# A four-layer convolutional mixer on one Trainium2 core: displacement weights copied into PSUM bank by bank, and a spectrum stage cut into 64x64 blocks

**Profiler page.** The page is one execution under the profiler, slowest core; times in us unless marked ns, Lnnn a source line. Parts: engine busy times, 40 slices in busy tenths (PEclk is TensorE's granted clock), DMA queues, the critical chain, the costliest instruction groups (busy, mean ns, idle before and its releaser), DMA issues.

```text
span 881.7 us, 8610 instructions
## 1 busy us (share of the span) xinstructions
PE 706.9 (80%) x3350; PEld 392.8 (45%) x3350; DVE 572.6 (65%) x616; ACT 328.1 (37%) x445; POOL 382.4 (43%) x212
## 2 busy tenths in 40 slices
PE   1959256855869599999989899599889988898666
PEld 0655055755867256444333355243443333243222
DVE  6896878994564812610143424479999997962797
ACT  3612760001001144200144311259789958421433
POOL 5610049999344072100023300317998979400260
PEclk9989679998879899999999999899899999998788
DMA  5001125011160452760201710200000000000002
GB/s 169 0 29 30 36 60 87 8 31 36 37 119 1 127 188 102 258 255 1 95 13 75 243 53 0 76 0 0 1 1 1 1 1 1 1 1 1 12 0 95
DMA packets 37292, 49.48 MB, mean 56 GB/s; under 512 B 2300, under 2 KB 25660, under 8 KB 35924
## 3 DMA queue, kind: packets, MB, share of 16 engines
q1 hardware_dynamic: 37252, 48.94, 17.8%
HBM read 28.19 MB, written 10.49 MB: 44 GB/s over the span
## 4 chain that ended last, share of the span: by engine, by line
PE 47%; DVE 27%; POOL 10%; DMA 6%; issue 5%; ACT 4%; SPq 0%; POOLq 0%; DVEq 0%; ACTq 0%
DVE psum L402 13%; PE psum L813 7%; DMA arena<-arena 4%; PE psum L751 4%; PE psum L911 3%; PE psum L784 3%; POOL arena L1885 3%; PE psum L1038 3%; POOL arena L1888 3%; PE psum L1010 3%; PE psum L727 3%; PE psum L897 2%; DVE psum L432 2%; PE psum L1133 2%; PE psum L828 2%
## 5 line engine op out<-in xcount | busy, mean ns | idle before, releaser
L402 DVE SCALAR_TENSOR_TENSOR psum<-arena,psum 128x1024 f32<-128x1024 f32 x120 | 154.6, 1288 | 3.8
L1966 POOL TENSOR_TENSOR arena<-arena 128x1024 f32<-128x1024 f32 x72 | 143.5, 2036 | 11.9 <-ACT arena L1728 11.6
L751 PE MATMUL psum<-arena 128*128 128x128 f32 x800 | 100.4, 288 | 33.6 <-DVE arena L471 26.8
L751 PEld LDWEIGHTS psum<-arena 128*128 128x128 f32 x800 | 94.7, 149 | 39.2 <-DVE arena L471 29.0
L471 DVE TENSOR_TENSOR arena<-arena,psum 128x2048 f32<-128x2048 f32 x32 | 71.2, 2281 | 31.1 <-DMA arena<-arena 11.6
L1728 ACT ACTIVATE arena<-arena 128x1024 f32<-128x1024 f32 x76 | 87.2, 1181 | 4.6 <-POOL arena L1966 4.5
L1010 PE MATMUL psum<-arena 64*64 64x512 f32 x704 | 87.3, 610 | 0.9 <-ACT arena L1772 0.9
L1921 POOL TENSOR_TENSOR arena<-arena 128x512 f32<-128x512 f32 x16 | 20.2, 1264 | 118.2 <-DVE arena L1373 115.3
L813 PE MATMUL psum<-arena 128*128 128x512 f32 x144 | 63.8, 602 | 0.0
L471 POOL TENSOR_TENSOR arena<-arena 128x2048 f32<-128x2048 f32 x12 | 49.6, 4145 | 30.9 <-PE psum L751 18.9
L1645 ACT ACTIVATE arena<-psum 128x512 f32<-128x512 f32 x8 | 4.1, 602 | 128.8 <-PE psum L751 128.8
(11 more groups left out here) (234 smaller groups left out, 1332.2 us busy)
## 6 DMA issues: line engine op xcount, KB each, us to landing
arena<-fc_w_dram SPq DMA_DIRECT2D x10, 1024.0 KB, 11.9
bounce<-arena SPq DMA_DIRECT2D x32, 256.0 KB, 2.0
arena<-bounce SPq DMA_DIRECT2D x32, 256.0 KB, 5.6
arena<-arena SPq DMA_DIRECT2D x8, 620.0 KB
arena<-arena SPq DMA_DIRECT2D x8, 600.0 KB, 10.8
arena<-x_dram SPq DMA_DIRECT2D x4, 512.0 KB, 5.1
out_dram<-arena SPq DMA_DIRECT2D x4, 512.0 KB, 2.6
arena<-sp_w_dram SPq DMA_DIRECT2D x1, 1152.0 KB
```

The lines of the kernel that those rows point to most:

```text
L402: return eng.scalar_tensor_tensor(dst, tap_view(t, a, b), wt, filter_acc, ALU.mult, ALU.add)
L751: m = pe.matmul(psum[:, 4 * hf + xx // 4, xx % 4 * P:(xx % 4 + 1) * P], prods[n % NB][:, xx * P:(xx + 1) * P], ident, start=(first and xx ...
L1966: g.tensor_tensor(dst, dst, tap_tmp(n), ALU.add).then_inc(s_ta, 1)
```

**Old kernel.**

| what | value |
| --- | --- |
| median of 3 runs | 883.49 us (880.99 to 886.13) |
| the profiled execution's own time | 883.47 us |
| its span, first to last instruction | 881.7 us |
| busy share of the span | PE 80%, DVE 65%, POOL 43%, ACT 37% |
| granted clock of PE, mean | 0.928 |
| layer 0, products of both halves | 145.4 to 279.4 us |
| layer 1, spectra, routing and main loop | 426.9 to 499.8 us |

**Reference program.**

```python
samp = (v00 * (1 - wx) + v01 * wx) * (1 - wy) + (v10 * (1 - wx) + v11 * wx) * wy
return jnp.einsum('hwpc,hwp->hwc', samp, m)
```

```python
xf = jnp.fft.rfft2(xp, axes=(1, 2), norm='ortho')
weight = jnp.einsum('bfc,hwf->bhwc', routeing.astype(cw.dtype), cw)
xs = jnp.fft.irfft2(xf * weight, s=(H, W), axes=(1, 2), norm='ortho')
out = xp * spatial_weight + xs
```

**Change tried.** In layer 0:

- Each shifting transfer is cut into one of 48 partitions and one of the remaining 14 or 12.
- A fifth product buffer is added, in space that `Wd` had.
- ACT copies eight of the nine weights of `first_rest` back into PSUM, into banks 4 and 5, as soon as DVE has used the four weights that each bank held. DVE's products at positions 16, 17, 18, 20, 22 and 23 read them there; POOL's three still read SBUF.
- Between the halves ACT copies the results and the second half's weights alternately by banks, so that DVE may begin after the first bank of weights. Which 16 weights go to PSUM changes with it: i = 0, 1, 2 of each j and (3, j = 0). In the first group of the second half i goes 3, 0, 4, 1, 2: it begins with a product of POOL.

In layer 1:

- A spectrum is four 64 x 64 matmuls in place of two of 128 x 128. Bank `half` now holds what comes from partitions `64 * half` on: the block of `f2` in the rows `to == half`, that of `f2s` in the other rows.
- The coefficients `cwe` are laid out by blocks to match.
- The inverse sums over both parts itself: two matmuls of 128 rows and 64 columns, one on `ya` and one on `yb`, with the inverse block stacked twice. POOL's addition is gone. The inverse stands before `spectrum(i + NS)` in PE's order, and ACT copies the inverse out before it copies a spectrum.

```diff
-        prods = [words(at, COLS) for at in (z_base, z_base + COLS, r1 + HALVES * COLS, r1 + (HALVES + 1) * COLS)]
+        prods = [words(at, COLS) for at in (z_base, z_base + COLS, r1 + HALVES * COLS, r1 + (HALVES + 1) * COLS,
+                                            wd_at + 9 * XG)]
...
-                for i in (range(ND), (0, 3, 1, 4, 2))[hf]:
+                for i in (range(ND), (3, 0, 4, 1, 2) if j == ORDER[0] else (0, 3, 1, 4, 2))[hf]:
...
-        by_pool = [n in POOL_IN_FIRST_HALF or (hf == 1 and slots[1][i, j] >= PSUM_WEIGHTS) for n, (hf, j, i) in enumerate(plan)]
+        second = {(i, j): 3 * a + i for a, j in enumerate(ORDER) for i in range(3)}
+        second[3, ORDER[3]] = 15
+        by_pool = [n in POOL_IN_FIRST_HALF or (hf == 1 and (i, j) not in second) for n, (hf, j, i) in enumerate(plan)]
...
         def await_product_inputs(eng, n):
             hf, j, i = plan[n]
-            if slots[hf][i, j] >= PSUM_WEIGHTS:
+            if by_pool[n]:
                 eng.wait_ge(s_wd[hf], 1)
             elif hf:
-                eng.wait_ge(s_wd[1], 2)
+                eng.wait_ge(s_wd[1], second[i, j] // 4 + 2)
+            elif n >= PSUM_WEIGHTS:
+                eng.wait_ge(s_wd[0], n // 4 - 2)
...
-                        sp.dma_start(XSd[lo:hi, j - (j > 2)], XSc[lo + d:hi + d, :, hf * P:(hf + 1) * P]).then_inc(s_shift[j - (j > 2)], 16)
+                        for lo, hi in ((lo, lo + 48), (lo + 48, hi)):
+                            sp.dma_start(XSd[lo:hi, j - (j > 2)], XSc[lo + d:hi + d, :, hf * P:(hf + 1) * P]).then_inc(s_shift[j - (j > 2)], 16)
...
-                pe.matmul(psum[:, 2 * (i % 2), :], dft[:, sel], V[b][:, t, :], start=True, stop=True)
-                pe.matmul(psum[:, 2 * (i % 2) + 1, :], dft[:, sel + 2], V[b][:, t, :], start=True, stop=True).then_inc(s_f2, 1)
+                for half in range(2):
+                    rows = slice(64 * half, 64 * half + 64)
+                    for to in range(2):
+                        m = pe.matmul(psum[64 * to:64 * to + 64, 2 * (i % 2) + half, :], dft[rows, sel + 2 * (half != to), rows],
+                                      V[b][rows, t, :], start=True, stop=True)
+                m.then_inc(s_f2, 1)
...
+                if i >= 1:
+                    n = i - 1
+                    pe.wait_ge(s_ya, n + 1)
+                    pe.wait_ge(s_yb, n + 1)
+                    if n >= 2:
+                        pe.wait_ge(s_i2e, n - 1)
+                    for half, weighted in enumerate((ya, yb)):
+                        rows = slice(64 * half, 64 * half + 64)
+                        m = pe.matmul(psum[rows, 6 + n % 2, :], dft[:, 5 if n % WT == 0 else 6, rows], weighted[n % 2],
+                                      start=True, stop=True)
+                    m.then_inc(s_i2, 1)
+                if i < TILES:
                     if i + NS < TILES:
                         spectrum(i + NS)
...
-                if i >= 1:
-                    n = i - 1
-                    pe.wait_ge(s_y, n + 1)
-                    if n >= 2:
-                        pe.wait_ge(s_i2e, n - 1)
-                    pe.matmul(psum[:, 6 + n % 2, :], dft[:, 5 if n % WT == 0 else 6], y_w[n % 2], start=True, stop=True).then_inc(s_i2, 1)
...
-            for hf in range(2):
-                act.wait_ge(s_acc, ND * ND * (hf + 1))
-                for q in range(4):
-                    a.activation(outT[:, hf, 4 * q:4 * q + 4, :], psum[:, 4 * hf + q, :].rearrange("p (x q) -> p x q", x=4),
-                                 ACT.Copy).then_inc(s_outT, 1)
-                if hf == 0:
-                    act.wait_ge(s_wd[1], 1)
-                    act.wait_ge(s_outT, 4)
-                    a.activation(psum[:, 0:4, :].rearrange("p t q -> p (t q)"),
-                                 Wds[1].rearrange("p i j g -> p (i j g)")[:, 0:COLS], ACT.Copy).then_inc(s_wd[1], 1)
+            act.wait_ge(s_wd[0], 1)
+            for q in range(2):
+                act.wait_ge(s_pd, 4 * (q + 1))
+                a.activation(psum[:, 4 + q, :], first_rest[:, 4 * q:4 * q + 4, :].rearrange("p d g -> p (d g)"), ACT.Copy).then_inc(s_wd[0], 1)
...
+            j0, j1, j2, j3, j4 = ORDER
+            act.wait_ge(s_acc, ND * ND)
+            act.wait_ge(s_wd[1], 1)
+            copy_sampled(0, 0)
+            copy_sampled(0, 1)
+            act.wait_ge(s_outT, 1)
+            second_weights(0, 0, 3, j0)
+            second_weights(3, 0, 1, j1).then_inc(s_wd[1], 1)
+            copy_sampled(0, 2)
...
+            second_weights(15, 3, 1, j3).then_inc(s_wd[1], 1)
+            act.wait_ge(s_acc, 2 * ND * ND)
+            for q in range(4):
+                copy_sampled(1, q)
...
-            for i in range(TILES):
-                pool.wait_ge(s_ya, i + 1)
-                pool.wait_ge(s_yb, i + 1)
-                if i >= 2:
-                    pool.wait_ge(s_i2, i - 1)
-                g.tensor_tensor(y_w[i % 2], ya[i % 2], yb[i % 2], ALU.add).then_inc(s_y, 1)
```

More of the change, by code:

```diff
@@ L251, in mixer_kernel @@
         filters32 = words(o, 3 * 1024)[0:PARTS * NF]
-        cwe = words(o, 2 * 1024)[0:PARTS * NF].rearrange("p (a m) -> p a m", a=2); o += 2048
+        cwe = words(o, 2 * 1024)[0:PARTS * NF].rearrange("p (t q m) -> p t q m", t=WT, q=4); o += 2048
         spw = words(o, 1024)[0:PARTS * NF]; o += 1024
@@ L469, in product @@
             hf, j, i = plan[n]
-            weight = weight_of(hf, j, i).rearrange("p (x g) -> p x g", g=GH).unsqueeze(3).to_broadcast([P, XX, GH, CG])
+            weight = weight_of(n).rearrange("p (x g) -> p x g", g=GH).unsqueeze(3).to_broadcast([P, XX, GH, CG])
             return eng.tensor_tensor(prods[n % NB].rearrange("p (x g c) -> p x g c", g=GH, c=CG),
@@ L870, in _ @@
                         pe.wait_ge(s_yb, i)
-                    pe.matmul(psum[:, 4, :], filters[:, t * P:(t + 1) * P], route[:, b, :], start=True, stop=True)
-                    pe.matmul(psum[:, 5, :], filters[:, PIX + t * P:PIX + (t + 1) * P], route[:, b, :], start=True, stop=True).then_inc(s_wri, 1)
+                    for half in range(2):
+                        at = (2 * t + half) * P
+                        m = pe.matmul(psum[:, 4 + half, :], filters[:, at:at + P], route[:, b, :], start=True, stop=True)
+                    m.then_inc(s_wri, 1)
+                if i >= 1:
[10 more added lines that the diff above has]
+                if i < TILES:
                     if i + NS < TILES:
@@ new lines, in _, with copy_sampled, second_weights @@
+            for q in range(2):
+                act.wait_ge(s_pd, 4 * (q + 1))
+                a.activation(psum[:, 4 + q, :], first_rest[:, 4 * q:4 * q + 4, :].rearrange("p d g -> p (d g)"), ACT.Copy).then_inc(s_wd[0], 1)
+            def copy_sampled(hf, q):
+                a.activation(outT[:, hf, 4 * q:4 * q + 4, :], psum[:, 4 * hf + q, :].rearrange("p (x q) -> p x q", x=4),
+                             ACT.Copy).then_inc(s_outT, 1)
+            def second_weights(slot, i, n, j):
+                return a.activation(psum[:, slot // 4, slot % 4 * XG:(slot % 4 + n) * XG].rearrange("p (s g) -> p s g", g=XG),
+                                    Wd1[:, i:i + n, j, :], ACT.Copy)
@@ L1697, in _ @@
             a.activation(route[:, 0:2, :], psum[0:PARTS * NF, 4:6, :], ACT.Copy).then_inc(s_rtc, 1)
-            for i in range(TILES + 2):
-                if i + NS < TILES:
-                    copy_spectrum(i + NS)
-                if i >= 2:
-                    n = i - 2
+            for i in range(TILES + 1):
+                if i >= 1:
+                    n = i - 1
                     b, t = divmod(n, WT)
@@ L2092, in dft_constants @@
                     f2s[a, m, q] = e.real if part else -e.imag
-    mats = [f1.T, f2[0].T, f2[1].T, f2s[0].T, f2s[1].T, np.linalg.inv(f2[0]).T, np.linalg.inv(f2[1]).T,
-            np.linalg.inv(f1).T]
+    blocks = [[np.linalg.inv(f2[a])[64 * h:64 * h + 64, 64 * h:64 * h + 64].T for h in range(2)] for a in range(2)]
+    twice = [np.vstack([np.hstack(pair)] * 2) for pair in blocks]
+    mats = [f1.T, f2[0].T, f2[1].T, f2s[0].T, f2s[1].T, twice[0], twice[1], np.linalg.inv(f1).T]
     return np.stack(mats, 1).astype(np.float32)
```

54 lines of the change are left out of this document (33 added, 21 removed).

**Effect.** Faster: a run takes 4.4% less time than it did.

The changed kernel takes 846.74 us (median of 4 runs, 843.30 to 847.27) against 882.84 for the kernel before beside it (4 runs): a ratio of 0.9561, 95% interval 0.953 to 0.9592. 847.4 was predicted, with 841 to 859 as the range. The profiled execution took 846.58, its span 844.9.

The account below looks back on a forecast made before the run. Bound by PE's work (47% of the chain) and waits it shares, chiefly a 38.04 us shifting transfer: layer 0's products 23.8, first spectra 2.7 and main loop 9.6 make 36.1 off 883.47, giving 847.4 us, range 841 to 859.

Parts of the forecast that it names:

- End of the first half: Layer 0: with late weights in PSUM, POOL's products end at 200.65 and the half at 206.0 instead of 214.73 us.
- Turn: Layer 0, between the halves: two result copies and 0.8 us of weights, DVE starting at 207.9, PE idle 2.4 us.
- Second half: Layer 0: 24 products at 1.82 us plus 1.65 for a clock drop, ending at 255.55 instead of 279.39.
- the drop that I counted: Layer 0, after the idle PE between the halves: a second fall of PE's clock, costing 1.65 us.
- Transfers: Layer 0: the cut shifting transfers land far ahead of need, 6.5 us or 5.0 + 8.5 for one j.
- First spectra: Layer 1, ahead of the main loop: three spectra near 3.05 us instead of 5.35, 0.4 on the fourth; 2.7 in all.
- Main loop: Layer 1: tiles of 2.62 us, then 2.03 without a spectrum; 39.45 against 49.06, a gain of 9.6.
- The rest: Everything from the rows' inverse of layer 1 to the end: predicted gain 0.
- The third switch: Layer 1's loop: coefficients' matmuls might pay another 0.17 us for a tiling mode change; loop 1.9 longer, end at 849.3.
- halves in sequence: Rival, layer 1's loop: the inverse's two halves run one after the other, 11.7 us back, 859; chance 0.07.
- transfers that don't spread: Rival, layer 0: j = 3 lands near 247.8 as before, the first term is lost, 871; chance 0.05.
- blocks that don't overlap: Rival, layer 1: no two blocks of the array work at once, a tile is 6.04 us, 896, slower; chance 0.03.

Follow-up runs that it names:

- e2: Only the layer 1 edits on the kernel before, layer 0 as before: 873.39 us, ratio 0.9889 (0.9855 to 0.9923).
- e4: The changed kernel without ACT's refill of PSUM in the first half, DVE's six late products reading weights in SBUF: 855.50 us, ratio 0.9699.
- e9: The changed kernel again, unchanged, on another chip beside the kernel before: 845.71 us, ratio 0.9554.
- e7: The changed kernel with all four result copies ahead of all weights between the halves and one signal at the end, as before: 850.71 us, ratio 0.9621.
- e3: The changed kernel with each shifting transfer whole again (62 or 60 partitions): 873.85 us, ratio 0.9887.
- e5: The changed kernel plus matmuls nobody reads: four around the routing ahead of layer 1's main loop, a half one in each of its last four tiles: 841.81 us, ratio 0.9522.
- e8: The kernel before once more, unchanged, for a second profile: 880.42 us in its one run.
- e12: The changed kernel plus only the four matmuls nobody reads ahead of layer 1's main loop, none in its last tiles: 842.51 us, ratio 0.9498.
- e11: e5 plus matmuls nobody reads: four ahead of position 19 of layer 0's first half, eleven around layer 1's group means: 842.40 us, ratio 0.9514.
- after: First profile of the changed kernel, nothing added, against the kernel before: profiled execution 846.58 us, span 844.9.

**Why the prediction was right, and where its terms were not.**

The total of 847.4 against 846.74 is right because, between the two first profiles, two errors and one chance offset each other: layer 0 gave 4.3 us more, the loop 7.1 less, and the untouched rest 4.2 more. That they cancel so closely is luck. These are two single executions; by the medians of the parts alone, layer 0 gave 26.7 (23.8 predicted) and layer 1 10.9 (12.3 predicted; 6.8 to 12.8 by e2's interval), not the 5.0 of the table. The old loop lost the clock in three of its four profiles, though not in the first, which fills the table's column.

- **End of the first half.** Right. The step holds in order and size: POOL's products from 189.04 (189.7 predicted), half's end 205.13 (206.0), PE idle 4.01 ahead of it (some 4). e4 shows the cause: without the refill 9.6 us are lost.
- **Turn.** Right. DVE starts at 206.83 (207.9). ACT's first two weight instructions end 0.6 us after the first two copies; I took 0.8 between bounds of 0.47 and 1.2.
- **Second half.** Its gain was under-estimated by 3.2 us, in two terms. A product at a clock of 1.00 takes 42.14/24 = 1.756 us. My 1.82 came from a row of three, and a row's length holds some 0.2 us at its end besides (one product alone takes 1.97, three 5.46, 24 take 42.14), so 24 of them were 1.5 us too dear. And the drop that I counted after PE's idle 2.4 us did not come in the first profile: PE idled 2.33, and the clock stayed at 1.00. In e9, the same kernel, it came behind 2.34 us and cost 1.66, where 1.65 was counted; after 5.29 us it came too (e7). So this second part is a matter of the execution.
- **Transfers.** Right: e3 brings the wait back. Stage by stage from DVE's first product, the products last 133.98 us before, 121.42 with cut transfers alone, 115.56 in e4 (with the turn and the order too), 106.47 with the refill: 12.6, 5.9 and 9.1 us.
- **First spectra.** Right: 2.5 against 2.7.
- **Main loop.** The step that failed is "PE is busy without a gap", read from the old loop and carried over to the new one, with every tile priced by rows at a clock of 1.00. Shapes and waits were right: 2.56 a tile (2.62), 2.11 in the tail (2.03), the inverse 1.01 and the spectrum 1.02 in the chain (1.04 each), and 40.20 for the loop where the clock stays up (39.45). What was missing is that PE's work became shorter while DVE's did not. The shorter fifth spectrum, which stands just ahead of the routing, left PE idle for 3.06 us before the routing's transposes, where it was 2.36 before, and in the tail PE waits 0.52 in each tile. The clock fell behind both. By e5 that costs 6.2 of the 7.1 us that the loop fell short. Most of the rest is the added matmuls' own cost: from behind the last spectrum to the loop's end e5 takes 12.44 us, e9, which kept its clock there, 11.54. I had looked for a clock drop in layer 0 and in no other place. The sign that I had named, 61 us from the first spectrum to the rows' inverse, was missed with 67.96; e5, with the clock up, has 61.67.
- **The rest.** Forecast at nothing and 4.2 us faster; but it is 377.70 in e8, the kernel before, too, so the edits did not shorten it. In the first profile, for instance, 16 matmuls that ran near its end took 8.80 us, and 7.15 in e8. Likewise its loop, at 48.90, was quicker than e8's 50.74. Over all profiles the rest is 377.6 to 378.3 us in ten, and longer in e12 (383.72) and in the three whose loop kept the clock throughout: 381.86 in the first profile, 379.26 in e5, 381.04 in e11. So a part of what a loop gains by its clock may be lost behind it; the runs don't tell this from chance.
- **The third switch.** The Trainium skill's page "TensorEngine Tiling (Array Packing)", section "Key Properties", says that changing the tiling mode drains TensorE. The trace agrees for the spectrum, which takes 1.02 us in the loop where 0.87 is its price in a row. The coefficients take 0.53 where they took 0.54 before, so the third switch that would have made the time 849.3 does not show.
- **Rivals.** All three are false by the rows shown: inverse at 1.01 (1.9 for halves in sequence), DMA share 0.92 (0.14 for transfers that don't spread), tiles of 2.56 (6.04 for blocks that don't overlap).

**What to carry to other kernels.**

When a change makes PE's work shorter than that of the engine that it waits for, price its matmuls at both clocks and ask at each new idle stretch whether the clock will still be there behind it; a few matmuls that nobody reads, put in the idle time, gave back 4 to 5 us here (841.81 against 846.74 and 845.71). Cut a slow transfer before speeding up what waits for it: the same edits of layer 0 moved its end by 4 us with the old transfers and by 15 more than the cut alone with the new ones. And take the stages of two profiles of the old kernel before reading a gain off a stage, and run each part alone: the stages of one profile on each side put layer 1 at 5.0 us, where its part alone gave 10.9.

**What the runs showed of the hardware that was not expected.**

- The granted clock fell in a loop in which PE had work for 4.45 of 6 us (454 to 460 in after, tiles with gaps of 0.52 us), with no gap above 0.6 us.
- Behind one and the same gap, 2.33 or 2.34 us after 14 us of steady work, the clock stayed at 1.00 in some executions of the same code (after, e5, e12) and fell in others (e1, e9).
- Two executions of one program differ in where the clock falls (422 or 417 us), while their times are 846.58 and 845.21 us.
- How much DVE and POOL slow each other depends on one operand of DVE: 4.71 and 5.65 us a product with both of DVE's inputs in SBUF, 2.20 and 3.61 with one in PSUM.
- Two instructions of 128 rows and 64 columns run side by side: a pair of f32 matmuls of 512 columns takes 1.01 us, with the change of shape, where one after the other they would take some 1.9 by the prediction's estimate.
